# Graph attention on one core: the one-hot column of the last tile's lookup is made earlier, and turned in another PSUM bank

**Profiler page.** One profiled execution on the slowest core, in us unless ns is written; L12 is line 12 of the kernel. 1 busy time (PEld: TensorE's weight loads), 2 busy tenths in 40 slices (PEclk: granted clock), 3 DMA queues, 4 the chain that ended last, 5 costly groups with the idle time before them and its releaser, 6 DMA issues.

```text
span 480.2 us, 6221 instructions
## 1 busy us (share of the span) xinstructions
PE 465.6 (97%) x2234; PEld 213.7 (44%) x2234; DVE 308.9 (64%) x554; ACT 244.0 (51%) x389; POOL 135.2 (28%) x114
## 2 busy tenths in 40 slices
PE   8999999999999999999999999999999999997894
PEld 3444444444444444444544444444544444443341
DVE  6889999943939635729497148703488634884326
ACT  2453777724695652933249337831268542694002
POOL 1003888887888873000020000000020000100021
PEclk9999999999999999999999999999999999999798
DMA  8879999663694963952259967920437761760434
GB/s 291 328 247 416 351 359 320 193 223 89 203 372 137 382 226 124 369 209 87 89 147 393 396 235 277 374 106 12 164 113 283 274 252 59 270 220 25 86 91 153
DMA packets 32721, 107.35 MB, mean 224 GB/s; under 512 B 4850, under 2 KB 4975, under 8 KB 24754
## 3 DMA queue, kind: packets, MB, share of 16 engines
q1 hardware_dynamic: 20338, 86.87, 48.9%
q10 hardware_dynamic: 8912, 17.57, 10.2%
q0 software_dynamic: 3440, 2.51, 3.8%
HBM read 90.05 MB, written 17.30 MB: 224 GB/s over the span
## 4 chain that ended last, share of the span: by engine, by line
PE 84%; DVE 6%; DMA 4%; issue 2%; SPq 1%; ACT 1%; DVEq 0%
PE ps_g L1277 33%; PE ps_g L1278 33%; PE ps_g L1198 6%; DMA adj_raw<-adj_t 4%; PE ps_a L1198 3%; PE ps_a L1318 1%; PE ps_cnt L1198 1%; PE ps_b L1198 1%; DVE x_lo L610 1%; DVE ind L578 1%; SPq L340 1%; PE ps_g L1250 1%; PE ps_g L1251 1%; ACT sel L1078 1%; DVE y_row L514 1%
## 5 line engine op out<-in xcount | busy, mean ns | idle before, releaser
L1277 PE MATMUL ps_g<-x_hi,sel 128*128 128x512 f16 x768 | 292.4, 381 | 0.7 <-ACT sel L1078 0.7
L1278 PE MATMUL ps_g<-x_lo,sel 128*128 128x512 f16 x768 | 292.3, 381 | 0.0
L1078 ACT ACTIVATE sel<-ind,down 128x512 bf16<-128x512 bf16 x246 | 155.2, 708 | 102.4 <-DVE ind L578 76.0
L399 POOL DMA_INDIRECT adj_val_space<-adj_t,adj_index_space x80 | 118.7, 1484 | 64.6 <-DVE adj_index_space L644 40.6
L1277 PEld LDWEIGHTS ps_g<-x_hi,sel 128*128 128x128 bf16 x768 | 75.5, 98 | 91.3 <-issue 1.9
L1278 PEld LDWEIGHTS ps_g<-x_lo,sel 128*128 128x128 bf16 x768 | 75.5, 98 | 90.2 <-issue 2.0
L578 DVE TENSOR_SCALAR ind<-adj_raw 128x2048 bf16<-128x2048 f32 x62 | 77.2, 1246 | 18.2 <-ACT sel L1078 8.8
L595 DVE TENSOR_TENSOR count<-count,ind 128x2048 bf16<-128x2048 bf16 x50 | 61.2, 1225 | 1.6
L1057 ACT ACTIVATE x_hi<-x_space,up 128x512 f16<-128x512 f32 x32 | 20.8, 712 | 38.9 <-DVE up L628 38.9
L514 DVE SCALAR_TENSOR_TENSOR y_row<-g_row,w_off,x_row 128x512 f32<-128x512 f32 x28 | 20.7, 740 | 21.9 <-ACT x_row L1126 13.9
L426 POOL COPY ends<-edge_sb 128x2 int32<-128x2 int32 x1 | 0.2, 183 | 106.1 <-DVE row_top L790 106.1
(11 more groups left out here) (253 smaller groups left out, 320.1 us busy)
## 6 DMA issues: line engine op xcount, KB each, us to landing
adj_raw<-adj_t SPq DMA_DIRECT2D x62, 1024.0 KB, 6.6
x_row<-x SPq DMA_DIRECT2D x8, 1024.0 KB, 5.5
x_space<-x SPq DMA_DIRECT2D x7, 1024.0 KB, 13.5
g_table<-g_row ACTq DMA_DIRECT2D x7, 1024.0 KB, 4.9
out<-y_row ACTq DMA_DIRECT2D x7, 1024.0 KB, 10.2
adj_raw<-adj_t SPq DMA_DIRECT2D x8, 256.0 KB, 5.0
adj_val_space<-adj_t,adj_index_space POOLq DMA_INDIRECT x80, 5.3
row_table<-x_row ACTq DMA_DIRECT2D x1, 1026.0 KB, 8.0
```

The costliest lines, as they stand in the source:

```text
L399: pool.indirect_dma_start(out=adj_val[:, c:c + 1], out_offset=None, in_=adj_flat, in_offset=bass.IndirectOffsetOnAxis(ap=adj_index[:, c:c ...
L1078: nc.scalar.activation(sel[:, s % SEL_BUFS, t], ind[:, s % IND_BUFS, t], ACT.Copy, scale=down[:, n:n + 1]).then_inc(sel_made, 1)
L1277: nc.tensor.matmul(ps_g[k][:], w, x_hi[:, n], start=(n == 0), stop=False)
L1278: last = nc.tensor.matmul(ps_g[k][:], w, x_lo[:, n], start=False, stop=(n == NT - 1))
```

**Timings so far.**

- median of 3 runs: 481.29 us (480.91 to 483.12)
- the profiled execution: 481.96 us, of which the span of its instructions 480.2 us
- TensorE: 97% busy, mean granted clock 0.99
- VectorE, ScalarE, GpSimd: 64%, 51%, 28% busy
- HBM: 90.05 MB read, 17.30 MB written, 224 GB/s over the span

**Task.**

```python
q = (inst_feature[sub] @ Wq.T + bq).reshape(-1, HEADS, DK)
k = (inst_feature[obj] @ Wk.T + bk).reshape(-1, HEADS, DK)
att = ((q * k).sum(-1) / np.sqrt(DK)).T
scores = zeros((HEADS, n, n)).at[:, sub, obj].set(att)
scores = where(mask, -inf, scores)            # no neighbour
scores = scores.at[:, di, di].set(1e-07)
attn = softmax(scores, axis=2)
aggregator_factor = attn.sum(axis=0) / HEADS
x = _layernorm(x + aggregator_factor @ inst_feature)
```

**Modification.**

`mark_home` is split. `mark_lane` makes the one-hot matrix of the lane that PE turns, `mark_block` that of the block. In the loop `edge_weights`, `mark_lane(a + 1)` and `mark_block(a)` now stand ahead of the wait for the lookup; before, `mark_home(a + 1)` stood at the loop's end. The turned matrix goes to `ps_a[:, 1]`, not to a part of `ps_b`. PE's `edge_parts` stands after bank 1 of chunk 5, not after bank 0.

```diff
-        def mark_home(dve, a):
+        def mark_lane(dve, a):
 
             nc.vector.tensor_scalar(home_i[:, 0:1], edge_sb[:, bass.ds(a, 1), 0], P - 1, None, ALU.bitwise_and)
+            dve.drain()
+            nc.vector.tensor_copy(home[:, 0:1], home_i[:, 0:1])
+            dve.drain()
+            nc.vector.tensor_scalar(hot, lane[:], home[:, 0:1], None, ALU.is_equal).then_inc(hot_made, 1)
+
+        def mark_block(dve, a):
+
             nc.vector.tensor_scalar(home_i[:, 1:2], edge_sb[:, bass.ds(a, 1), 0], P.bit_length() - 1, None,
                                     ALU.logical_shift_right)
             dve.drain()
-            nc.vector.tensor_copy(home[:], home_i[:])
+            nc.vector.tensor_copy(home[:, 1:2], home_i[:, 1:2])
             dve.drain()
             nc.vector.tensor_scalar(block_mark, lane[:, 0:NT], home[:, 1:2], None, ALU.is_equal)
-            nc.vector.tensor_scalar(hot, lane[:], home[:, 0:1], None, ALU.is_equal).then_inc(hot_made, 1)
 
         def take_home(dve, a):
 
             dve.wait_ge(hot_turned, a + 1)
-            nc.vector.tensor_copy(look, ps_b[:, 2 * P:3 * P]).then_inc(look_made, 1)
+            nc.vector.tensor_copy(look, ps_a[:, 1, 0:P]).then_inc(look_made, 1)
 
         def edge_weights(dve, tiles):
 
             with dve.Fori(0, tiles) as a:
+                mark_lane(dve, a + 1)
+                mark_block(dve, a)
+                dve.drain()
                 dve.wait_ge(looked, a + 1)
...
-                mark_home(dve, a + 1)
                 take_home(dve, a + 1)
...
-            group(GR - 1, {1: lambda: mark_home(dve, 0)})
+            group(GR - 1, {1: lambda: mark_lane(dve, 0)})
             take_home(dve, 0)
...
             def turn_home(a):
 
                 pe.wait_ge(hot_made, a + 1)
-                nc.tensor.transpose(ps_b[:, 2 * P:3 * P], hot, ident[:]).then_inc(hot_turned, 1)
+                nc.tensor.transpose(ps_a[:, 1, 0:P], hot, ident[:]).then_inc(hot_turned, 1)
...
-                           between_banks={(CH // 2, 1): edge_lookup, (CH // 2 + 1, 0): edge_parts}, count_at=CH // 2)
+                           between_banks={(CH // 2, 1): edge_lookup, (CH // 2 + 1, 1): edge_parts}, count_at=CH // 2)
```

**After the run.** The edit saved 1.4% of the run time.

The changed kernel takes **474.77 us** (median, 474.28 to 475.47) against 481.10 for the kernel before beside it: a ratio of 0.9863, 95% interval 0.9841 to 0.9886, or 6.6 us less (5.5 to 7.6). Run again later it took 474.50 against 481.02, 0.9866 (0.9849 to 0.9883). The forecast was 474.6 and faster; the profiled execution, the longest of the four, took 475.47 where 475.29 was reckoned from the one profiled before.

The account below looks back on a forecast made before the run. TensorE, busy 97% of the span, was taken as the bound, standing for VectorE's late `hot`. Stand 4.31, turn 0.19 and slow stretch 2.17 sum to 6.67 us: 481.29 − 6.67 = 474.6 us, range 473.9 to 476.8.

Parts of the forecast that it names:

- The cause of the wait: TensorE stood 4.2 us before the turn for `hot`, which VectorE could have made while waiting 2.40 us for the lookup.
- The three terms: TensorE's last group: stand before the turn 4.31 us, slow turn 0.19, slow matmuls behind it 2.17; sum 6.67 us.
- the third term: Bulk behind the turn at a clock of 0.50: 11 matmuls in 4.54 us instead of 2.37, so 2.17 us go.
- The bounds on VectorE: Loop entry 0.26 us and `mark_lane` at most 1.02: `hot` ready by 440.16, 0.97 us before TensorE wants it.
- The rival that made the entry as long as 4.3 us: VectorE's loop entry slow, `hot` at 444.20, TensorE waits 3.07 us: 477.7 us; partly-in-time rival, 8 in 100.
- The later product: Pair product one bank later, at 448.34, `pair_mark` ended at 447.40: slack 0.94 us; one bank earlier TensorE waits 0.8.
- The rival in which the turn itself keeps the clock low: Stall goes but the slow stretch behind the turn stays: gain 4.50 us, time 476.8; 4 in 100.
- the trace does not agree: Against the skill's transpose rule: after the first turn the next matmul came 0.11 us later, at a clock of 1.00.
- The scatter of the corrected rows: Behind the pair product: moves from 457.31 to 452.35; the four reads follow from 459.58 to 454.62.
- the slack of 1.4 us against the last rows: Last read lands at 460.1, first mix of the last rows at 461.51, so TensorE's stream still ends last.
- the scatter's other wait: Plain rows in the table, issued at 442.53, land 8.0 us later at 450.5, still before the scatter at 452.35.

Follow-up runs that it names:

- shortened to 2.0 us: Changed kernel with `mark_lane(a + 1)` moved behind the four small copies after the wait for the lookup: 476.91 us, ratio 0.9917.
- the filled stand: Kernel before with 20 unused matmuls of 512 columns on TensorE between lookup and turn: 479.48 us, ratio 0.9954.
- the moved product: Kernel before with only the pair product moved one bank later: 481.61 us, ratio 1.000.
- the other bank: Kernel before with only the turned matrix put in `ps_a[:, 1]` instead of `ps_b`: 481.55 us, ratio 1.000.
- the late factors: Changed kernel with three more drained fills on VectorE ahead of the pair product's factors: 476.07 us, ratio 0.9893.
- the old place: Changed kernel with the pair product put back after bank 0 of chunk 5: 475.89 us, ratio 0.9881.
- the repeat: Changed kernel as it is, timed and profiled once more: 474.50 us, ratio 0.9866.
- a stand of 2.9 us: Changed kernel with `mark_lane(a + 1)` moved behind the reciprocal: 479.23 us, ratio 0.9960, spread 477.57 to 480.34; once more, one execution of 479.22 us.

**Why the prediction was right.**

**The cause of the wait** was read rightly: VectorE's order, not its speed. Filled, or shortened to 2.0 us, the stand changed the time about as reckoned, and without the turn altogether the time is that of the changed kernel.

**The three terms.** The stand and the slow turn with the clock were put at 4.31 and 0.19 + 2.17; the filled stand, which takes only the latter two, gave 2.2 us against 2.36, and left 4.4 for the stand. In the two profiles the step from the lookup to the product fell from 12.39 to 7.41 us with eight matmuls more between; with these at 0.215 each that is 4.98 + 1.72 = 6.70 us, against the sum of 6.67.

That the third term fits the medians so well is partly luck, since it was read from one execution. The 39 executions of the kernel before that were timed beside the experiments fall in two sorts: 19 with a mean clock of 0.990 or 0.991 and a median of 481.7 us, 20 with 0.993 or 0.994 and 480.9. The profile before is of the first sort, and so are those of the moved product and of the other bank, where the same sum gives 2.6 and 2.3 us for the slow stretch. No profile shows an execution of the second sort, so where its slow stretch lies is open.

**The bounds on VectorE.** The loop entry, put at 0.26 us, took 0.07, from 438.71 to 438.78, and `mark_lane` 0.75 us, less than its bound of 1.02: `hot` was done 1.4 us ahead, not 0.97. The rival that made the entry as long as 4.3 us did not come about. The Trainium skill's rule on a taken branch, in "Runtime: NRT & Kernel Launch", section on instruction fetch, is not refuted by that; no run here shows such a stall.

**The later product.** The slack was put at 0.94 us; the rows show 0.94, the late factors 0.89, and the old place a stand of 0.84 against 0.8.

**The clock.** The rival in which the turn itself keeps the clock low fell: two turns in a dense stream, and a turn behind twenty matmuls, left it at 1.00. What the Trainium skill, in "TensorE: Matmul & The Clock Gate", Part 4, says of transposes and the clock gate is neither borne out nor refuted by that: these turns are single, and no run here gives TensorE a stretch of transposes alone. Where the prediction says that the trace does not agree, it says more than its rows show.

**What was mis-sized** lies off the path. The scatter of the corrected rows started where it was put, 452.13 for 452.35, but landed 3.2 us after its issue, in the repeat 3.4, before 2.1; the reads began at 455.45, not 454.62, so the slack of 1.4 us against the last rows shrank to 0.65 by the same sum (455.45 + 1.80 + 3.4 = 460.65 against 461.30). And the scatter's other wait, for the plain rows in the table, is nearly as late: with the product one bank earlier it was that write which released the scatter.

```profile
451.91 1.03 POOL L450 DMA_INDIRECT row_table<-x_space,late_index  x1 [2.83 <-DMA row_table<-x_row]
```

Why the scatter lands later in two profiles stays open. The earlier start alone is not the reason: without the last turn it started at 451.75 and landed in 2.1 us.

**What to carry to other kernels.**

Where the busiest engine waits for another, look at what the other did while it itself waited for the busy one: work that needs nothing of the answer belongs ahead of that wait. Price a stand of TensorE by its length and by the slow stretch that may follow, and read that stretch from the granted clock, not from the waits. When a stand is taken out, everything behind it comes early: reckon the next meeting point and move it if its partner is late, as the product was here.

**What the runs showed of the hardware that was not expected.**

The slow stretch need not begin in the stand, nor come each time. Behind a stand of 2.9 us the clock fell, in the one profile that shows it, 1.3 us after TensorE had begun to work again, and by the mean clocks in eight of ten executions, so that one kernel spread over 2.8 us. Behind stands of 0.84, 1.2 and 2.0 us it did not fall in the profiles; with the 4.2 us of the kernel before it had fallen before the work went on, with a mean of 0.75 over the stand. What decides when it falls, and in which executions, was not tested.
